# One 32-key round per group for the softmax shift, a rebuilt beginning, and a last spread on two queues

**Trace summary.** One profiled execution on the slowest core, in us unless ns is written; L12 is line 12 of the kernel. 1 busy time (PEld: TensorE's weight loads), 2 busy tenths in 40 slices (PEclk: granted clock), 3 DMA queues, 4 the chain that ended last, 5 costly groups with the idle time before them and its releaser, 6 DMA issues.

```text
span 1213.1 us, 18191 instructions
## 1 busy us (share of the span) xinstructions
PE 1043.7 (86%) x7100; PEld 376.7 (31%) x7100; DVE 631.0 (52%) x1129; ACT 859.8 (71%) x937; POOL 300.4 (25%) x349
## 2 busy tenths in 40 slices
PE   3059999999999999999999999999998899886664
PEld 1012222332334233333333233323332233323312
DVE  5324032575474656484557546565647344734464
ACT  1127988888878888778888878888787987892010
POOL 6204024041402332231314141224123011400130
PEclk9559999999999999999999999999999999998766
DMA  5643414181317224441427141803352023200310
GB/s 178 164 98 109 111 57 102 19 157 36 85 56 136 34 67 106 64 105 56 109 34 144 57 82 39 161 9 87 87 74 32 2 52 46 35 1 10 50 21 11
DMA packets 65565, 87.47 MB, mean 72 GB/s; under 512 B 8208, under 2 KB 48192, under 8 KB 65472
## 3 DMA queue, kind: packets, MB, share of 16 engines
q1 hardware_dynamic: 63536, 82.91, 31.7%
q0 software_dynamic: 1936, 3.32, 1.0%
HBM read 50.74 MB, written 18.62 MB: 57 GB/s over the span
## 4 chain that ended last, share of the span: by engine, by line
PE 44%; ACT 17%; DVE 14%; issue 12%; DMA 6%; SPq 3%; POOL 2%; POOLq 0%; DVEq 0%; ACTq 0%
PE psum L719 44%; ACT probs L663 15%; DMA vs<-v_c 5%; DVE row_max L1171 3%; DVE vs L1284 2%; DVE vs L1291 2%; SPq L371 2%; POOL vs L557 1%; DVE k_stack L1512 1%; ACT L663 1%; ACT L695 1%; POOL xm L540 1%; DVE xa L1258 1%; SPq L330 1%; POOL vs L548 1%
## 5 line engine op out<-in xcount | busy, mean ns | idle before, releaser
L663 ACT ACTIVATE probs<-psum 128x1024 f32<-128x1024 f32 (+1 forms) x832 | 799.0, 1022 | 219.2 <-PE psum L719 217.6
L719 PE MATMUL psum<-probs,v_aug 128*9 128x512 f32 (+1 forms) x3328 | 415.2, 597 | 0.1
L719 PE MATMUL psum<-q_stack,k_stack 64*128 64x512 bf16 (+1 forms) x1664 | 291.1, 388 | 48.4 <-ACT probs L663 37.0
L719 PEld LDWEIGHTS psum<-q_stack,k_stack 64*128 64x128 bf16 (+1 forms) x1664 | 71.7, 94 | 415.5 <-ACT probs L663 351.5
L557 POOL TENSOR_TENSOR vs<-r_c,vs 128x512 f32<-128x512 f32 x64 | 86.1, 1356 | 103.0 <-DVE tmp L1438 57.5
L719 PEld LDWEIGHTS psum<-probs,v_aug 128*9 128x9 f32 (+1 forms) x3328 | 61.7, 89 | 157.5 <-issue 145.4
L1171 DVE TENSOR_REDUCE row_max<-psum 128x8 f32<-128x1024 f32 x64 | 78.1, 1220 | 45.2 <-PE psum L719 44.7
L1291 DVE TENSOR_TENSOR_SCAN vs<-w_c,vs 128x514 f32<-128x514 f32 x64 | 89.3, 1395 | 21.7 <-POOL vs L548 19.9
L540 POOL TENSOR_TENSOR xm<-tmp,xa 128x512 f32<-128x512 f32 x40 | 43.0, 1090 | 207.8 <-DVE tmp L1278 207.8
L1218 DVE COPY o_raw<-psum 128x512 f32<-128x512 f32 x32 | 22.1, 690 | 96.8 <-PE psum L719 96.7
L719 PE MATMUL psum<-k_stack,q_stack 48*128 48x128 bf16 x512 | 26.5, 223 | 46.1 <-DMA q_stack<-q_stacked 29.8
(11 more groups left out here) (175 smaller groups left out, 1072.1 us busy)
## 6 DMA issues: line engine op xcount, KB each, us to landing
vs<-v_c SPq DMA_DIRECT2D x64, 257.0 KB, 7.6
ctx_t<-in_mask SPq DMA_DIRECT2D x8, 1601.0 KB, 6.5
k_stacked<-k_parts SPq DMA_DIRECT2D x48, 200.1 KB
k_stack<-k_stacked SPq DMA_DIRECT2D x32, 300.2 KB, 6.7
ctx_t<-in_ctx_t SPq DMA_DIRECT2D x24, 400.0 KB, 6.4
q_stacked<-q_parts SPq DMA_DIRECT2D x96, 64.0 KB, 2.5
q_stack<-q_stacked SPq DMA_DIRECT2D x32, 192.0 KB, 7.2
ctx_t<-in_ctx_t SPq DMA_DIRECT2D x8, 401.0 KB, 6.3
```

The source lines that it names most:

```text
L663: nc.scalar.activation(probs[turn_step % NP][t][0:w, :, :], ps[t][0:w, :, :], ACT.Exp).then_inc(exped.sem, 1)
L719: return nc.tensor.matmul(dst, lhsT, rhs, start=start, stop=stop)
```

**Timings so far.**

| what | value |
|---|---|
| time, median of 3 (lowest, highest) | 1214.65 us (1214.0, 1216.17) |
| the profiled execution: its time, its span | 1214.94 us, 1213.1 us |
| busy, share of the span: TensorE matmuls, ScalarE, VectorE, GpSimd | 86%, 71%, 52%, 25% |
| mean granted TensorE clock, share of full | 0.948 |
| last piece of the first context landed, by the GpSimd issue that it released | before 10.96 us |
| first exponential begins | 77.91 us |
| one turn, from one spread of the values (368.77) to the next (499.07) | 130.3 us |
| in the turn from 372 to 502.3: TensorE matmuls waiting for the row maxima | 1.6 us, 3 times |
| the same turn: TensorE matmuls waiting for the exponentials | 2.5 us, 7 times |
| the same turn: ScalarE's exponentials waiting for TensorE | 23.4 us, 36 times |

**Task.**

```python
q = hidden_state @ Wq + bq                       # 256 x 256
k = ctx @ Wk + bk; v = ctx @ Wv + bv             # 1601 x 64 each
scores = einsum('bkgld,bksd->bkgls', q, k) * scale + mask
attn = softmax(scores, axis=-1)
x = layer_norm(einsum('bkgls,bksd->bkgld', attn, v) @ Wo + bo + hidden_state)
xa = ln(x); xxx = tanh((xa + sx * maa_x) @ maa_w1) ...
def step(s, rkvw):                               # over the 256 tokens
    a = k_t[..., :, None] * v_t[..., None, :]
    out = einsum('bhi,bhij->bhj', r_t, u * a + s)
    return a + w_t[..., :, None] * s, out
x1 = x + group_norm(out) * gn_w * g @ Wo.T
out = x1 + sigmoid(xr2 @ Wfr.T) * (relu(xk2 @ Wfk.T)**2 @ Wfv.T)
```

**Modification.**

- The shift is the maximum over the first 32 keys, in one round per set of heads (32 matmuls of 32 columns, two reduces of one bank each), where four rounds of 8 matmuls of 128 columns stood. The rounds come at step 33 and 10 (before 31 to 34 and 9 to 12), the turn of the second shift at step 12 (before 14).
- Beginning: context first on the queue, weights of the queries behind it; projection no longer waits for the clearing, which VectorE and GpSimd share; each piece has a bank of its own; the keys are split in two halves; ScalarE's queue takes half of the query stores and of the stack loads; the first mask is looked at in turn 7; the next context is loaded ahead of the stores. The late weights come in another order, behind GpSimd's clearing.
- Tail: the last element's values are spread by SyncE (five digits) and GpSimd (three); GpSimd's last mixed tile comes ahead of the second pair of first states (in every turn); counting and raising the flag come later in the last turn.

Cut to its core:

```diff
-KV_FIRST = (7, 5, 7, 5)
+KV_FIRST = (0, 1, 2, 3)
-A_ROUNDS = [31, 32, 33, 34]
-B_ROUNDS = [9, 10, 11, 12]
+A_ROUND, B_ROUND = 33, 10
+LAST_SPREAD = ((0, 2, 4, 6, 7), (1, 3, 5))
+FIRST_KEYS = 32
...
@@ SyncE, the beginning
                 load_ctx(lo)
                 load_x_t(lo)
                 if not general:
-                    load_mask(lo)
+                    sp.dma_start(w_q[:, :, :], ...).then_inc(early_q.sem, 16)
+                    sp.dma_start(chan[:, :, :], dram["chan"]).then_inc(early_q.sem, 16)
+                    sp.dma_start(ident[:, :], dram["ident"]).then_inc(early_q.sem, 16)
+                sp.wait_ge(kv_proj.sem, kv_proj.at(lo))
+                load_ctx(lo + 1)
+                sp.wait_ge(q_proj.sem, q_proj.at(lo))
+                load_x_t(lo + 1)
+                if not general:
                     sp.wait_ge(cleared.sem, 1)
+                    sp.wait_ge(cleared_up.sem, 1)
                 store_k_parts(lo)
-                store_q_parts(lo)
-                load_stacks(lo, 0)
+                store_q_parts(lo, (1,))
+                load_stacks(lo, 0, (0,))
...
+                        if step == 2 and it == hi - 1 and not general:
+                            load_mask(lo)
...
-                            spread_v(c)
+                            spread_v(c, range(HD) if it < hi else LAST_SPREAD[0])
@@ GpSimd
                         for n in range(4):
                             mixed(c, n)
+                            if n == 1 and b is None:
+                                spread_rest(c)
                         first_state(c, 0)
+                        mixed(c, 4)
                         first_state(c, 1)
-                        mixed(c, 4)
...
+            link(nc.gpsimd.memset(k_stack[1][32:64, :, :], 1.0))
+            link(nc.gpsimd.memset(q_stack[1][32:64, :, :, :], 0.0))
+            link(nc.gpsimd.memset(k_stack[1][96:128, :, :], 1.0))
+            nc.gpsimd.memset(q_stack[1][96:128, :, :, :], 0.0).then_inc(cleared_up.sem, 1)
+            pool.wait_ge(cleared_up.sem, 1)
             pool.wait_ge(ctx_in[NK - 1].sem, ctx_in[NK - 1].at(0))
             for dst, src in late:
@@ ScalarE, project
+                biased(0)
+                biased(1)
+                high(0)
+                biased(2)
+                mid(0)
+                biased(3)
+                high(1)
+                mid(1)
...
+                act.wait_ge(q_low.sem, q_low.at(a))
+                store_queries(act, a, 0)
+                act.wait_ge(cleared.sem, 1)
+                act.wait_ge(k_out.sem, k_out.at(a))
+                act.wait_ge(q_out.sem, q_out.at(a))
+                load_stack_half(act, a, 0, 1)
@@ TensorE
-            def sub_round(n, g, r):
-                t, pair = r // 2, r % 2
+            def sub_round(n, g):
                 pe.wait_ge(stack_in[g].sem, stack_in[g].at(n))
-                pe.wait_ge(sub_reduced[g].sem, sub_reduced[g].at(n, r))
-                for u in range(4):
-                    hd, lc = u // LC, u % LC
+                for u in range(16):
+                    t, pair, hd, lc = u // 8, u // 4 % 2, u // LC % 2, u % LC
                     for half in range(2):
                         p0 = HALF * half
-                        last = mm(psum[:, 6 + half, P * u:P * u + P],
+                        last = mm(psum[:, 6 + half, FIRST_KEYS * u:FIRST_KEYS * u + FIRST_KEYS],
                                   q_stack[g][p0:p0 + DOT, t, 2 * pair + hd, P * lc:P * lc + P],
-                                  k_stack[g][p0:p0 + DOT, t, 0:P])
+                                  k_stack[g][p0:p0 + DOT, t, 0:FIRST_KEYS])
...
-                    if step == 14:
+                    if step == 12:
                         turn_shift(b, 1)
...
             pe.wait_ge(early_in.sem, early_in.at(0))
-            pe.wait_ge(cleared.sem, 1)
             pe.wait_ge(v_ones.sem, 1)
@@ VectorE
-            def reduce_round(n, g, r):
-                dve.wait_ge(sub_scored[g].sem, sub_scored[g].at(n, r + 1))
-                nc.vector.tensor_reduce(row_max[:, 8 * r:8 * r + 8],
-                                        psum[:, 6:8, :].rearrange("p a (u k) -> p (a u) k", k=P), AX.X, ALU.max)\
-                  .then_inc(sub_reduced[g].sem, 1)
+            def reduce_round(n, g):
+                dve.wait_ge(sub_scored[g].sem, sub_scored[g].at(n))
+                for half in range(2):
+                    last = nc.vector.tensor_reduce(row_max[:, :].rearrange("p (r a u) -> p r a u", a=2, u=4)[:, :, half, :],
+                                                   bank(6 + half).rearrange("p (r u k) -> p r u k", u=4, k=FIRST_KEYS),
+                                                   AX.X, ALU.max)
+                last.then_inc(sub_reduced[g].sem, 1)
...
-                    if it == B and not general:
-                        count_over()
-                        raise_flag()
...
+                        if it == B and not general:
+                            dve.wait_ge(xt_turned.sem, xt_turned.at(c))
+                            count_over()
```

More of the change, by code:

```diff
@@ L35 @@
 HALF_STEPS = STEPS // GQ
+SPLIT = [(0, 801), (801, 800)]
 NP = 3
@@ L223, in build @@
         stack_in = [sig(f"stack_in{g}", 64) for g in range(GQ)]
-        sub_scored = [sig(f"sub_scored{g}", 4) for g in range(GQ)]
-        sub_reduced = [sig(f"sub_reduced{g}", 4) for g in range(GQ)]
+        sub_scored = [sig(f"sub_scored{g}") for g in range(GQ)]
+        sub_reduced = [sig(f"sub_reduced{g}") for g in range(GQ)]
         shift_neg = [sig(f"shift_neg{g}") for g in range(GQ)]
@@ L246, in build @@
         spread_in = [sig(f"spread_in{j}", 16) for j in range(HD)]
+        spread_last = {j: sig(f"spread_last{j}", 16) for j in LAST_SPREAD[1]}
         a_ready, s_ready, y_ready = sig("a_ready", HD), sig("s_ready", HD), sig("y_ready", HD)
@@ L265, in vec, with split_turn, mask_turn, load_stack_half @@
             return chan[:, n, c:c + 1]
+        def split_turn(a):
+            return a - 1 - a // B
+        def mask_turn(a):
+            return (a - 1) % B
+        def load_stack_half(eng, n, g, half):
+            k0, p0 = 4 * g + 2 * half, HALF * half
+            eng.dma_start(k_stack[g][p0:p0 + DOT, :, :],
+                          k_st_d[n % B][k0:k0 + 2].rearrange("k r d s -> (r d) k s")).then_inc(stack_in[g].sem, 16)
+            eng.dma_start(q_stack[g][p0:p0 + DOT, :, :, :].rearrange("p t h l -> p (t h) l"),
+                          q_st_d[n % B][4 * k0:4 * k0 + 8].rearrange("h r d l -> (r d) h l")).then_inc(stack_in[g].sem, 16)
+        def store_queries(eng, a, c):
+            for r, n in enumerate(Q_PARTS):
+                eng.dma_start(q_st_d[a % B][16 * c:16 * c + 16, r], q_parts[:, n, c, :]).then_inc(q_out.sem, 16)
+        def spread_done(c, j):
+            if j in LAST_SPREAD[1]:
+                if c % B == B - 1:
+                    return spread_last[j].sem, spread_last[j].at(c // B)
+                return spread_in[j].sem, spread_in[j].at(c - c // B)
+            return spread_in[j].sem, spread_in[j].at(c)
+        def spread_digit(eng, j, done):
+            p0 = 32 * (j % 4) + 16 * (j // 4)
+            src = v_c[p0:p0 + 16, :, :].rearrange("p e l -> p (e l)").rearrange("p (a n) -> p a n", a=1)
+            eng.dma_start(vs[:, j, :, :].rearrange("p e l -> p (e l)"), src.broadcast_to([16, HD, EC * (L + 1)]))\
+               .then_inc(done.sem, 16)
         def elements(it, lo):
@@ L280, in late_loads @@
             yield w1[:, :, :], c["L1_xattn_maa_w1"].rearrange("(c p) n -> p c n", p=P)
+            for n in ["Wr", "Wk", "Wfk", "Wfr", "Wfv"]:
+                yield wsq[n][:, :, :], c[n + "_t"].rearrange("(c p) n -> p c n", p=P)
+            yield raw_v[:, :, :], c["Wv_t"].rearrange("(c p) n -> p c n", p=P)
+            yield raw_g[:, :, :], c["Wg_t"].rearrange("(c p) n -> p c n", p=P)
+            yield heads[:, :], c["heads"]
+            for m in range(HD):
+                yield heads_turned[16 * m:16 * m + 16, :], c["ident"][0:16, 0:16]
             for f in range(4):
@@ L316, in load_mask @@
             def load_mask(a):
-                sp.wait_ge(kv_proj.sem, kv_proj.at(a))
+                if mask_turn(a) < B - 1:
+                    sp.wait_ge(kv_proj.sem, kv_proj.at(a))
+                else:
+                    sp.wait_ge(mask_seen.sem, mask_seen.at(B - 2))
                 sp.dma_start(ctx_t[:, :, :], dram["mask"][a % B].rearrange("(c p) s -> p c s", p=P))\
@@ L324, in store_k_parts, with store_q_parts, load_stacks @@
                     sp.dma_start(k_st_d[a % B][:, r], k_parts[:, n, :]).then_inc(k_out.sem, 16)
-            def store_q_parts(a):
+            def store_q_parts(a, chunks=range(EC)):
                 sp.wait_ge(q_low.sem, q_low.at(a))
[L328 to L332, removed]
+                for c in chunks:
+                    store_queries(sp, a, c)
+            def load_stacks(n, g, halves=(0, 1)):
                 if n > 0:
@@ L337, in load_stacks @@
```

(101 more changed lines are left out.)

75 lines of the change are left out of this document (28 added, 47 removed).

**Predicted.** TensorE was taken to bound the turns, and a chain of dependent steps both ends. Savings of 22 us (beginning), 17 (turns) and 4 (tail), together 43, gave 1172 us, 8 times in 10 between 1158 and 1188.

**Effect.** The edit saved 3.1% of the run time.

The changed kernel takes 1178.31 us (median of four, 1177.03 to 1179.4) where the kernel before, timed beside it, takes 1215.41 us: a ratio of 0.9693, with a 95% interval from 0.9675 to 0.9711. The forecast was 1172 us, between 1158 and 1188. The profiled execution has a span of 1176.3 us against 1213.1.

| stretch | before | after | saved | forecast |
|---|---|---|---|---|
| start to first exponential | 77.91 | 57.02 | 20.89 | 22 |
| from there to the last element's output projection | 1029.50 | 1013.76 | 15.74 | 17 |
| from there to the end | 105.69 | 105.52 | 0.17 | 4 |
| one full turn (spread to spread) | 130.30 | 127.65 | 2.65 | 2.4 |

What follows compares the result with a forecast made beforehand.

Steps and rivals of the forecast that it cites:

- The beginning, forecast 22 us: Start to first exponential: a chain of dependent steps with engines idle gets 18 to 25 us shorter, say 22.
- 10, 2 to 3, 4 and 4.7 us gained, 2 to 3 lost: Beginning: no clearing wait 10, key halves 2 to 3, two store queues 4, one round 8.2 to 3.5; next context against.
- 2 to 3 us of queue and some contention: Beginning: cost of issuing the next context ahead of the stores, counted against the gains.
- the 4 us for sharing the stores out to two queues: Beginning: twelve query stores hold one queue for 8.54 us; shared by two queues, about 4 us less.
- The single short round in the beginning: Beginning: four score-and-reduce rounds cost 8.2 us; one round of 32 short matmuls and two half reduces about 3.5.
- The turns, forecast 17 us: Turns: about 1.2 us saved a group in the 15 groups behind the beginning, 17 us.
- The waits of TensorE for the row maxima: Turns: these waits, 0.86 us in the row and 1.6 us in the turn, go as well.
- the floor for the matmuls: Turns: with 32 columns the weight loads, 0.26 us per eight, should bound; a group falls from 1.56 to about 1.1 us.
- The feared way: Turns: shift's turn two steps behind the burst makes TensorE wait some 3 us in 15 groups; about 1233 us; slower 0.03.
- The tail, forecast 4 us: End of the kernel: counting and flag leave the path and the last mixed tile comes sooner, sum 4 us.
- counting and the flag: Tail: these, 1.8 us from 1118.85, leave the path.
- a mixed tile that comes sooner: Tail: the last mixed tile at 1150.74, held behind the spread, can come 2 us sooner.

**Why the prediction was right.**

The change makes the kernel faster by 37.1 us, 3.1%, and for two reasons: the first exponential starts at 57.0 us instead of 77.9 (20.9 us), and each full turn takes 127.65 us instead of 130.3 (15.7 us over the kernel). The forecast of 1172 us, within 1158 to 1188, had both in about this size. The 6 us by which it was too low come mostly from the tail. That beginning and turns came out so close is in part luck: parts of them were off by more, in both directions.

- **The beginning, forecast 22 us, is 20.9 us, but its parts were sized wrongly.** The forecast's own terms (10, 2 to 3, 4 and 4.7 us gained, 2 to 3 lost) add up to about 19 us, not 22. It let the projection start 10 us sooner without the clearing, when the whole context has landed. It started 16.6 us sooner (5.25 against 21.90): it waits for the first piece of the context alone, which landed at 5.1 us with the queries' weights now behind it, and two matmuls that ran ahead of it (20.06 to 21.90) come after it. What the forecast called 2 to 3 us of queue and some contention was larger: the stores of keys and queries met the late weights and the next element's context, the DMA share (the mean busy share of the 16 DMA engines, as the profile gives it) from 20 to 30 us was 1.07, and the last query store took 8.98 us to land where it took 2.02 before. With the next context put back behind these stores the first exponential came at 50.95 us, 6.1 sooner, and the kernel took 1173.9 us. With the clearing back ahead of the projection, so that it started 14.8 us later, the first exponential came only 5.4 us later. So 9.4 of these 14.8 us were lost, and the 4 us for sharing the stores out to two queues didn't come: half the stores held SyncE as long (8.61 us) as all of them (8.54). From the first key store to the first stack load it took 15.9 us in the kernel before, 22.6 in the changed kernel and 13.0 with the clearing back ahead, so some of these 4 us may be there when the engines are less busy; no run tries the queues alone. The Trainium skill's page "DMA: Bandwidth & Descriptors", section "Issuing engines are not separate DMA queues", states that transfers from all issuing engines run on the same 16 DMA engines and interleave, and that a second issuer saves only time of issue. The trace agrees: the query stores on ScalarE's and on SyncE's queue landed in 8.5 and 8.7 us (medians; 5.1 and 4.1 with the next context put back), and in the tail one queue and two took 72.98 and 73.00 us.
- **The single short round in the beginning, forecast 8.2 us down to 3.5, was 2.2 us.** The six microseconds it saved are the surest part of the 20.9: with four rounds of 128 keys put back the first exponential came 7.1 us later.
- **The turns, forecast 17 us, are 15.7 us, and it is the 32 columns that pay, not the single round.** With four rounds of 128 keys put back the turn was 130.3 us again and the kernel took 1201.6 us. With four rounds of 32 keys the turn was 127.5 us and the kernel took 1174.8 us, not told apart from one round. The waits of TensorE for the row maxima went as forecast, from 1.6 us a turn to none; with four short rounds they were 0.4 us, because a reduce over 32 keys takes 0.4 us instead of 1.2. The step that failed is the floor for the matmuls: the forecast took 0.26 us for eight weight loads as a bound and came to 1.1 us a group (the four rounds of one set of heads). The 32 matmuls took 0.56 us and the loads 0.61, 19 ns each, not 33. The matmul work fell by 1.0 us a group, then, and the waits by 0.8, yet a turn of two groups gained only 2.65 us, and four short rounds, with 1.0 us more of recorded matmul time a turn, cost no time: recorded times of such matmuls don't add up to the turn. Part went into a longer wait for the mixed rows (0.3 us before, 0.7 after, none with four short rounds): TensorE comes there sooner, and both half reduces (1.29 us) now stand ahead of these rows on VectorE. Nor did the 15 groups behind the beginning, two a turn, gain alike, as the forecast had it (15 times 1.2 us, which is 18 and not its 17). The five full turns that repeat gave 13.03 us and the way to the first spread of the values 2.86. The last full turn, in which VectorE now looks at the first mask for 3.55 us, gave 1.12, and behind it, up to the last element's output projection, 1.27 us were lost. In that last stretch TensorE waits 2.8 us for ScalarE in both kernels; behind this wait its granted clock was 0.50 (the 1.2 GHz level) from 1040 to 1042 us in the changed kernel, and 1.00 in the same place of the kernel before, from 1078 to 1080. The Trainium skill's page "TensorE: Matmul & The Clock Gate", section "Back-to-back issue gap", gives about 25 ns as the floor between matmuls of up to 64 columns; here 0.56 us for 32, which alternate between two halves of the partitions, are 17.5 ns each, below it, and the measurement decides.
- **The feared way, TensorE waiting for the shift two steps behind the burst, didn't happen.** In the turn TensorE's wait for row maxima is gone, and no wait for VectorE shows in front of the matmuls that turn the shift.
- **The tail, forecast 4 us, gave 0.2 us: this is where the sum failed.** The forecast was 2 us from counting and the flag and 2 us from a mixed tile that comes sooner. Counting and the flag were on the path, as said: with them put back, the way from the last-but-one element's output store to the spread (the transfers that lay out the last element's values for the state passes) grew from 17.01 to 18.55 us. But then TensorE's clock gave it back. In the changed kernel two products behind the spread ran at the 1.2 GHz level (granted clock 0.50 and 0.52) and took 1.97 and 3.68 us; in the kernel before, and with counting put back, they ran at 2.4 GHz and took 1.08 and 1.99 us. One more, ahead of the spread, had it the other way round (2.08 before, 1.13 after). With a fourth product at 3.78 us instead of 3.56, the four changes sum to 1.85 us (0.89 + 1.69 + 0.22 - 0.95), against 1.77 us of counting removed. Three other runs, with four rounds of either width and with the clearing back ahead, keep the tail's code as changed and had the full clock in those two products: from the last-but-one output store to the last one they took 88.1 to 88.4 us, the changed kernel 90.0 and the kernel before 90.2. So counting's 2 us are there when the clock is. The other term fails: the mixed tile did come sooner, by 2.3 us counted from the keys' copy, but the next matmul that mattered came only 0.46 us sooner, since it waits for VectorE, which works through state passes until then. At the same clock, with counting put back, the stretch behind the spread took 70.52 us against 70.62 in the kernel before. And the spread on two queues is worth nothing.

What stays open is how much of the beginning each other edit gives (halves of the keys, banks of their own, the order of the weights): they weren't tried apart. Nor is it shown what makes the granted clock fall in one kernel's tail and not in another's.

**What to carry to other kernels.**

Look for transfers that an earlier start will meet: the stores moved into the busiest stretch of the DMA engines, and a load that wasn't needed yet cost 6 us by standing ahead of them. When TensorE waits for a reduce of its result, narrow the result first; a round less may save nothing once the reduce is short. And in a thin chain of dependent steps don't add single microseconds of other engines to a forecast without asking at which clock TensorE's next products will run: a move of 1.8 us changed that for two of them.

**What the runs showed of the hardware that was not expected.**

- The same code of the tail took 73.00 us from the spread to the last store in the changed kernel and 70.47 us when only the beginning, over a thousand microseconds earlier, was altered, with the clearing put back ahead of the projection. Which products of a thin chain get the full clock isn't set by the chain's code alone.
- Weight loads recorded at 33 ns each beside matmuls of 128 columns were recorded at 19 ns beside matmuls of 32 (32 in 0.61 us). A busy time of overlapped loads is no lower bound.
- A query store of 64 KB landed in 2.0 us (median) in the kernel before, where the DMA share from the first key store to the first stack load was 0.42, and in 8.5 and 8.7 us on the two queues of the changed kernel, where it was 0.84. Queues of different engines slowed together: seven of the late weights, 256 KB each on GpSimd's queue, landed in 8.0 to 9.6 us there and in 4.2 to 4.7 us with the next context put back behind the stores.
